# Graph attention on one core: the split of a visit's weighted messages between VectorE and ScalarE moves from five and three tiles to four and four

### What does this kernel compute?

```python
attn  = leaky_relu((concat([Wh[src], Wh[dst]], -1) * a).sum(-1), 0.2) + edge_feat @ W_e.T
max_v = segment_max(attn, dst)
exp_v = exp(attn - max_v[dst])
alpha = exp_v / (segment_sum(exp_v, dst)[dst] + 1e-9)
agg   = segment_sum(alpha[..., None] * Wh[src], dst)      # [N, 4 * 32]
```

### What was edited?

One constant becomes smaller by one. VectorE's last weighing instruction covers two tiles instead of three, and ScalarE's loop covers tiles 4 to 7 instead of 5 to 7: sixteen instructions a visit instead of twelve.

```diff
-        GV = 5
+        GV = 4
```

### Where does the old version spend its time?

How to read it: one execution, slowest core, us unless ns; L and a number is a source line. 1 busy time by engine, 2 the same in 40 slices (tenths; PEclk the granted TensorE clock), 3 DMA queues, 4 the chain that set the end, 5 groups by cost and what they waited for, 6 DMA issues and landing times. The chain is left out here.

```text
span 9480.8 us, 147414 instructions
## 1 busy us (share of the span) xinstructions
PE 5219.2 (55%) x37721; PEld 4645.3 (49%) x38033; DVE 5507.4 (58%) x16969; ACT 2460.1 (26%) x8224; POOL 6533.9 (69%) x6790
## 2 busy tenths in 40 slices
PE   6677777777423333333336777777773333333334
PEld 5566666666323333333325777777772333333333
DVE  6899999999742222222247888888884222222223
ACT  2566666666520000000032333333331000000001
POOL 2677777777347777777726777777763777777774
PEclk6899999999755555555557888888885565565556
DMA  5222222222222222222232222222223222222223
GB/s 187 67 53 52 52 52 52 52 53 52 62 71 53 53 53 53 53 53 53 53 90 62 60 59 59 59 60 59 59 54 101 53 53 53 53 53 53 53 53 105
DMA packets 485154, 587.47 MB, mean 62 GB/s; under 512 B 234979, under 2 KB 363559, under 8 KB 485069
## 3 DMA queue, kind: packets, MB, share of 16 engines
q0 software_dynamic: 227104, 500.09, 20.7%
q1 hardware_dynamic: 257742, 86.41, 3.7%
q10 hardware_dynamic: 224, 0.10, 0.0%
HBM read 520.64 MB, written 65.45 MB: 62 GB/s over the span
## 5 line engine op out<-in xcount | busy, mean ns | idle before, releaser
L485 POOL DMA_INDIRECT s_rows<-table,s_slots x3328 | 3156.6, 948 | 1095.4 <-issue 1005.1
L1347 PE MATMUL s_pagg<-s_hot,s_rows 128*128 128x128 f32 x6656 | 1545.9, 426 | 2688.9 <-DMA s_rows<-table,s_slots 2688.9
L1347 PEld LDWEIGHTS s_pagg<-s_hot,s_rows 128*128 128x128 f32 x6656 | 1439.7, 328 | 2795.1 <-issue 2795.1
L485 POOL DMA_INDIRECT a_rows<-table,a_slots x1664 | 1644.6, 988 | 572.6 <-issue 487.4
L485 POOL DMA_INDIRECT p_rows<-table,p_slots x1664 | 1578.9, 949 | 553.8 <-issue 506.8
L1516 PE MATMUL p_pagg<-p_hot,p_prod 128*128 128x128 f32 (+1 forms) x9984 | 1451.1, 318 | 544.8 <-issue 490.2
L1331 DVE TENSOR_TENSOR sums<-sums,s_pagg 128x128 f32 x416 | 120.0, 288 | 2795.8 <-PE s_pagg L1347 2795.8
L1516 PEld LDWEIGHTS p_pagg<-p_hot,p_prod 128*128 128x128 f32 (+1 forms) x9984 | 1416.2, 221 | 579.7 <-issue 579.7
L1116 DVE TENSOR_REDUCE a_tmax<-a_pz 128x4 f32<-128x512 f32 x1664 | 1132.4, 684 | 16.4 <-PE a_pz L922 6.3
L922 PE MATMUL a_pz<-a_partsT,a_pick 96*128 96x128 bf16 x6656 | 663.0, 223 | 126.9 <-DVE a_tmax L1116 71.6
L1424 ACT ACTIVATE p_prod<-p_rows,p_fac 128x128 f32<-128x128 f32 x1664 | 508.8, 388 | 594.2 <-DMA p_rows<-table,p_slots 594.2
(11 more groups left out here) (261 smaller groups left out, 7371.2 us busy)
## 6 DMA issues: line engine op xcount, KB each, us to landing
s_rows<-table,s_slots POOLq DMA_INDIRECT x3328
a_rows<-table,a_slots POOLq DMA_INDIRECT x1664
p_rows<-table,p_slots POOLq DMA_INDIRECT x1664
x<-n_xout SPq DMA_DIRECT2D x42, 448.0 KB
table<-n_hout SPq DMA_DIRECT2D x42, 448.0 KB
t_eft<-in_ef POOLq DMA_DIRECT2D x14, 960.0 KB
shx<-t_fac SPq DMA_DIRECT2D x14, 960.0 KB, 5.6
p_fac<-shx SPq DMA_DIRECT2D x208, 64.0 KB
```

The source lines that it names most:

```text
L485: g.indirect_dma_start(rows[:, r, t, 0:width], None, table, bass.IndirectOffsetOnAxis(slots[:, r * G + t:r * G + t + 1], 0)).then_inc(land ...
L1347: ins = pe.matmul(pagg[:, q, 0:P], rows[:, r, t, :], hot[:, q, t, :], start=(t == 0), stop=(t == G - 1))
```

### How long did it take before?

| | before |
|---|---|
| time, median of 3 runs | 9480.04 us (9475.78 to 9484.09) |
| the profiled execution: time, span | 9482.44 us, 9480.8 us |
| busy in the span: PE, DVE, ACT, POOL | 5219.2, 5507.4, 2460.1, 6533.9 us |
| busy from 1100 to 1500 us (attention): PE, DVE, ACT, POOL | 314.2, 387.4, 266.0, 302.5 us of 400 |
| granted TensorE clock from 1100 to 1500 us | 0.98 |
| DVE's waits from 300 to 2250 us, all together | 32.6 us |
| ACT `a_agg` waiting for PE `a_pagg`, 300 to 2250 us | 18.3 us, 18 times |
| ACT `a_partsT` waiting for PE `a_pa`, 300 to 2250 us | 195.8 us, 186 times |

### What was expected?

The prediction took the ScalarE and TensorE ring as the bound: 156 of 208 visits times 0.88 us, 137 us, less a little for unseen slack, with VectorE's gain turned into waiting, gave 9605 us, range 9545 to 9650 us.

### Did it help?

Change in run time: +1.2%.

| | before | after |
|---|---|---|
| time, median of 4 runs | 9477.91 us | 9588.53 us |
| ratio, 95% interval | | 1.0117 (1.0104 to 1.0130) |
| the profiled execution: time, span | 9482.44, 9480.8 us | 9587.68, 9586.1 us |
| first to last `hotT`, 208 visits | 2170.1 us | 2287.9 us |
| visits of over 11.5 us, of the last 203 | 19 | 48 |

The kernel became slower by 110.6 us, and the attention stage alone became longer by 117.8 us in the profiled execution, in which it also began 12.0 us earlier (first `hotT` at 270.7 us instead of 282.7). A visit is measured here as the time from one `hotT` to the next.

The account below looks back on a forecast made before the run.

Parts of the forecast that it names:

- the ring decides, not ScalarE's busy time: Attention stage: ScalarE, though much less busy than VectorE, is bound with TensorE in a ring just as long as VectorE's pace.
- the ring was 10.12 us long and would be 11.0 us: From `hotT` to `hotT` in an ordinary visit: 10.12 us before; four more instructions before `agg` add 0.88 us.
- The two waits that the prediction named: ScalarE's idle 1.03 us before `partsT` and 0.18 us before `hotT`: TensorE's answers to ScalarE's own work, not slack.
- the forecast 0.88: Growth in us of an ordinary visit from four more ScalarE instructions right before `agg`, at 0.22 us each.
- one visit in four absorbs the 0.88 us: In about one longer visit of four, ScalarE stood 0.87 us before the copy to `aux`; the added 0.88 us is absorbed there.
- The forecast sum for the ring: Attention stage: 156 of 208 visits times 0.88 us, 137 us, less a little for ring slack the rows did not show.
- the time would be 9605 us: Whole kernel: predicted slower by 1.3%, range 9545 to 9650 us; chance of slower by over 0.2%: 0.86.
- the ring's term: Forecast loss from the longer ScalarE and TensorE ring: 137 us, trimmed to 125 us.
- VectorE's 0.13 us a visit would turn into waiting: VectorE's last weighing instruction loses one of three tiles, about 0.13 us a visit; with ScalarE's ring longest, this becomes waiting.
- The other side: Rival: VectorE alone sets the pace, ring slack everywhere; 208 times 0.13 us off, 9453 us; faster by over 0.2%: 0.08.
- the forecast 27 us: Worth of VectorE's lighter weighing if VectorE alone set the pace: 208 visits times 0.13 us.

### Why the prediction held on the ring and missed on its length and on the clock

**The main cause.** The attention stage makes 208 visits, each of 1,024 edges, and a visit is timed from one `hotT` (ScalarE's copy of the visit's transposed one-hot matrices) to the next. The change puts four small ScalarE instructions of 0.21 us each into a ring of ScalarE and TensorE that every visit passes through: `hotT`, weighing, `agg` (ScalarE's copy of the summed block), TensorE's transposes, `partsT` (ScalarE's copy of the last of them), TensorE's next tiles, `hotT`. With the same four instructions moved behind `agg`, into ScalarE's wait for TensorE, the kernel took 9453.9 us instead of 9588.5, and the kernel before 9479.2. With the four added and VectorE left as it was, it took 9596.9 us. Falls of TensorE's clock, more frequent in the longer ring, made about 45 us of the 110.6 us lost.

**That the ring decides, not ScalarE's busy time.** Right for the changed kernel. ScalarE was busy 266 of 400 us before and VectorE 387, and yet the work moved from VectorE to ScalarE cost 110.6 us. The Trainium skill, in Perfetto Trace Analysis, section Identifying the Most-Contended Engine, takes the engine with the highest occupancy for the one to optimize first. The traces bear that out for VectorE's half by itself: with one tile taken off VectorE and weighed by nobody, the kernel took 9459.3 us, 20 us less than before. They also show the limit of it here: the engine that gave up work was the busiest, the one that took it was not, and the kernel became slower.

**That the ring was 10.12 us long and would be 11.0 us.** This step failed. The ring was shorter than the pace, which VectorE set. Before, two `hotT` right behind a visit of 12.1 us, one slowed by a fall of the clock, stood 9.86 us apart:

```profile
1223.16 1.02 ACT L1038 ACTIVATE a_hotT<-a_phT 128x1024 bf16<-128x1024 bf16 x1 [0.18 <-PE a_phT L939]
...
1233.02 1.02 ACT L1038 ACTIVATE a_hotT<-a_phT 128x1024 bf16<-128x1024 bf16 x1 [0.18 <-PE a_phT L939]
```

The 10.12 us of an ordinary visit was VectorE's pace. The two waits that the prediction named, before `partsT` and before `hotT`, were TensorE's answers, as it said (1.03 and 0.18 us before, 1.03 and 0.17 us after). The slack hid elsewhere, before the copy to `aux` (the new maxima), which needs a transpose of TensorE's; TensorE had stood for VectorE's maxima, `a_tmax`, ahead of it:

```profile
1609.41 0.39 PE L919 MATMUL a_pz<-a_ident,a_far 128*128 128x512 bf16 x1 [0.53 <-DVE a_tmax L1116]
```

The copies in the same visit:

```profile
1611.00 0.27 ACT L1049 ACTIVATE aux<-a_phT 4x128 f32 x1
1611.76 0.31 ACT L1057 ACTIVATE a_wm<-aux 4x128 f32 x1 [0.49 <-ACT aux L1049]
```

From the `hotT` at 1608.92 us to `aux` it took 2.08 us before and 1.87 us after, since TensorE no longer comes late there; from `aux` to the next copy, `wm`, 0.76 and 0.69 us. So the weighing gave +0.84 us and the slack took 0.28 us, and the ordinary visit grew by 0.57 us instead of the forecast 0.88. The ring itself grew as the instructions say: 9.86 us and 0.84 us make 10.70 us, and the visits after without a fall of the clock took mostly 10.69 to 10.80 us.

**That one visit in four absorbs the 0.88 us and stays as it was.** Half right. Such a visit took 10.98 us before, where VectorE was late, and 10.80 us after, so it gave time back. Four visits in a row without a fall of the clock took about 41.5 us before (10.98 + 10.24 + 10.14 + 10.15) and 42.9 us after (10.80 + 10.71 + 10.70 + 10.69). That is 1.4 us, 52 times: about 72 us for the ring, as an estimate, and with ten useless matmuls a visit, which kept TensorE at work so that its clock did not fall from 1000 to 2000 us, the loss was 65 us. The forecast sum for the ring was 137 us, trimmed to 125 for slack that its rows did not show.

**What the forecast left out: TensorE's clock.** In the longer ring TensorE stands 1.47 us before it transposes `agg` in each visit, where it stood 0.59 us before, and its clock fell to half 20 times from 1000 to 2000 us instead of 10 times. Visits of over 11.5 us rose from 19 to 48 of 203. With ten useless matmuls in that wait there were none, and the kernel took 9544.1 us instead of 9588.5: about 45 us of the 110.6. The Trainium skill, in TensorE: Matmul & The Clock Gate, section A second HAM failure mode: psum-queue depth-cycling, tells of another kernel in which short idle times between groups of matmuls make the clock swing between its two levels. This trace agrees: in the 8 us before the fall at 1608 us TensorE's longest idle time was 1.47 us.

**That the time would be 9605 us.** The measured 9588.5 us lies close to it partly by luck: the ring's term was too large, 125 us against about 70, and the clock's, about 45 us, was missing. The two as measured make about 117 us, near the 117.8 us by which the attention stage grew in the profiled execution.

**That VectorE's 0.13 us a visit would turn into waiting.** Right. Its last weighing instruction fell from 549 to 419 ns, its waits from 300 to 2250 us rose from 31.6 us (the sum of its rows; the table before has 32.6) to 122.6 us, and the kernel in which ScalarE has the four more instructions and VectorE's work is put back took 9596.9 us, no different within the intervals.

**The other side, 9453 us if VectorE alone set the pace.** VectorE did set the pace before, but the ring had only about 0.3 us of slack in an ordinary visit (10.12 less 9.86 us), and the four instructions needed 0.84 us. As the worth of VectorE's half the forecast 27 us was near: 20 us came off when ScalarE's part was left undone (9459.3 us), and 25 us when it lay in a wait (9453.9 us).

### What carries over to other kernels?

Before moving work between engines, follow the receiver's turn from one instruction to the same one of the next turn and ask which of its waits are answers to its own work; only the others are slack. To find how long such a ring is without the engine that paces it, look at the turns right behind a slow one, where the ring catches up. Work that must move belongs into a wait for an answer, here behind the copy that starts TensorE and not ahead of it.

### What did the runs show of the hardware?

TensorE's granted clock fell to half although the engine had no long idle time. In the 8 us before the fall at 1608 us of the changed kernel it was busy 5.72 us and stood at most 1.47 us at a stretch. Of the 20 falls from 1000 to 2000 us, 19 lasted 3 to 4 us and one about 10 us, and a visit that held one took 11.6 to 12.7 us instead of 10.7. Why one visit holds a fall and its neighbours do not, no run here shows. Before, the same falls cost less: the visit slowed by the fall at 1172 us took 12.17 us and was followed by two of 9.86 and 9.85 us, because the ring was shorter than VectorE's pace and caught up. After, the visits behind a fall took 10.7 us like the others: nothing was left to catch up with.
